# A masked-attention kernel: ScalarE copies every turned pair behind the first group, the loads start at once, and the ends of the first group and of the kernel are reordered

**Profile.** How to read it: one execution, slowest core, us unless ns; L and a number is a source line. 1 busy time by engine, 2 the same in 40 slices (tenths; PEclk the granted TensorE clock), 3 DMA queues, 4 the chain that set the end, 5 groups by cost and what they waited for, 6 DMA issues and landing times.

```text
span 351.7 us, 7943 instructions
## 1 busy us (share of the span) xinstructions
PE 280.9 (80%) x3470; PEld 142.3 (40%) x3470; DVE 296.7 (84%) x356; ACT 253.6 (72%) x216; POOL 40.9 (12%) x45
## 2 busy tenths in 40 slices
PE   1249675779999989999999999999959696667730
PEld 1146454535445544455445445545423232212210
DVE  1780523799988989999999999999999999999944
ACT  1087563399888949999999899999837764646620
POOL 6011110001101000000000310000040000002201
PEclk9998999699999999999999999999999999999985
DMA  7999999999999968887989591000000000000000
GB/s 149 257 207 208 207 207 207 207 208 206 207 175 187 151 101 126 136 131 120 152 140 145 85 173 32 2 3 2 2 0 32 3 0 2 0 2 0 32 0 30
DMA packets 34817, 37.23 MB, mean 106 GB/s; under 512 B 672, under 2 KB 33504, under 8 KB 34784
## 3 DMA queue, kind: packets, MB, share of 16 engines
q0 software_dynamic: 33280, 33.56, 59.0%
q1 hardware_dynamic: 1504, 3.18, 3.2%
HBM read 69.24 MB, written 1.05 MB: 200 GB/s over the span
## 4 chain that ended last, share of the span: by engine, by line
PE 32%; issue 22%; DVE 21%; DMA 13%; ACT 9%; POOL 2%; POOLq 1%; DVEq 0%; ACTq 0%
PE acc L749 12%; DMA raw<-adj_dram 12%; DVE xm L534 10%; PE pairs L698 10%; PE acc L752 6%; DVE wts L542 5%; ACT mask L321 5%; ACT wts L335 3%; PE hist L714 3%; POOL rstd L278 1%; DVE mask L523 1%; PE misc L729 1%; DMA w_sb<-weights_in_dram 1%; ACT drow L351 1%; POOL raw L272 1%
## 5 line engine op out<-in xcount | busy, mean ns | idle before, releaser
L335 ACT ACTIVATE wts<-wts,q_bias 128x1024 f32<-128x1024 f32 x128 | 143.5, 1150 | 45.1 <-DVE wts L542 44.4
L542 DVE SCALAR_TENSOR_TENSOR wts<-pb,q_bend,xm 128x1024 f32<-128x1024 f32 x128 | 160.5, 1279 | 2.0 <-PE acc L752 1.8
L749 PE MATMUL acc<-wts,ent_sb 128*32 128x512 f32 x1024 | 135.4, 601 | 16.8 <-ACT wts L335 13.1
L321 ACT ACTIVATE mask<-pairs 128x2048 bf16<-128x2048 bf16 x53 | 99.0, 1875 | 28.9 <-PE pairs L698 28.9
L698 PE MATMUL pairs<-ident,raw 128*128 128x128 bf16 x1024 | 71.3, 226 | 13.2 <-DMA raw<-adj_dram 10.3
L534 DVE TENSOR_TENSOR xm<-mask,drow 128x2048 bf16<-128x2048 bf16 x64 | 78.1, 1220 | 2.3 <-ACT drow L351 2.3
L752 PE MATMUL acc<-wts,onesf 128*32 128x256 f32 x1024 | 78.6, 379 | 0.0
L698 PEld LDWEIGHTS pairs<-ident,raw 128*128 128x128 bf16 x1024 | 61.6, 102 | 34.3 <-issue 23.0
L752 PEld LDWEIGHTS acc<-wts,onesf 128*32 128x32 f32 x1024 | 33.1, 111 | 77.6 <-issue 77.6
L272 POOL DMA_DIRECT2D raw<-adj_dram x32 | 28.3, 884 | 173.6 <-PE pairs L698 170.9
L749 PEld LDWEIGHTS acc<-wts,ent_sb 128*32 128x32 f32 x1024 | 26.7, 109 | 42.0 <-ACT wts L335 27.9
(11 more groups left out here) (98 smaller groups left out, 101.2 us busy)
## 6 DMA issues: line engine op xcount, KB each, us to landing
raw<-adj_dram POOLq DMA_DIRECT2D x32, 1024.0 KB, 10.5
ent_sb<-ent_blocks_dram SPq DMA_DIRECT2D x1, 1024.0 KB, 7.5
x_sb<-x_dram SPq DMA_DIRECT2D x4, 256.0 KB, 8.6
out_dram<-y SPq DMA_DIRECT2D x4, 256.0 KB, 2.0
w_sb<-weights_in_dram SPq DMA_DIRECT2D x1, 32.5 KB, 2.1
```

The lines of the kernel that those rows point to most:

```text
L321: act.activation(mask[:, i % RING:i % RING + 2, 0:n], pairs[j % 2][:, :, 0:n], ACT.Relu, scale=2.0 ** LIFT).then_inc(act_mask_done, 1)
L335: act.activation(part, part, ACT.Exp, bias=q_bias[:, b:b + 1]).then_inc(w_done, 1)
L542: dve.scalar_tensor_tensor(wts[:, i % SLOTS, 0:n], pb[:, P * TILE0[g]:P * TILE0[g] + n], q_bend[:, b:b + 1], xm[:, i % XS, 0:n], ALU.max, ...
L749: pe.matmul(acc[0][to:to + Q, 0:n], ent_sb[:, b, Q * f:Q * f + Q], part[:, n * k:n * k + n], start=(b == 0), stop=(b == NB - 1))
```

**Old kernel.**

| | us |
|---|---|
| three runs: median (lowest to highest) | 354.25 (353.78 to 355.08) |
| the profiled execution, its time | 353.8 |
| its span in the trace | 351.7 |
| first exponential of the main loop starts | 66.94 |
| last `weigh` ends, ScalarE takes the sums | 336.41 |

**Reference program.**

```python
Wh, We = x @ W, entity_embs @ W
scores = (Wh @ a1)[:, None] + (We @ a2)[None, :]        # p of a row, q of an entity
e = where(scores > 0, scores, 0.2 * scores)
e = where(adj > 0, e, -9e15)
h = softmax(e, axis=1) @ entity_embs + x
y = x + elu(h)
out = (y - mean(y)) / sqrt(var(y) + 1e-5)               # over the 64 features
```

**Modification.**

- **Who copies.** Behind the first group ScalarE copies every pair: the 7 copies of VectorE in group 0's steps become ScalarE's. In the first group VectorE keeps the pairs 9, 11 and 13; of pair 15 ScalarE copies the first block and VectorE the second.
- **Loads.** The first adjacency load no longer waits for the weights. Chunk 7, the last of the first group, becomes two loads of 256 columns; pair 14 needs the first alone, pair 15 both.
- **Decoding.** The bound is now the minimum of two linear functions of the code, with slopes and bases made ahead (five small instructions in the set-up); behind the reduction two instructions stand ahead of `dcol` where four and `empty` stood, and `empty` comes last. VectorE instead of ScalarE copies the first row into `drow`.
- **The end.** VectorE copies the sums of the weights while ScalarE copies the weighted features, the part of ELU that doesn't need the exponential is made while ScalarE takes it (into a free slot of `wts`), and VectorE squares.

The diff, without declarations and unchanged lines:

```diff
 CHUNKS = STEPS // CHUNK
+LATE = NB // CHUNK - 1
...
             g, k = divmod(j, GROUP_PAIRS)
-            return g == 0 and k >= 9 and k % 2 == 1 or g == 1 and k % 3 == 2 or g == 2 and k in (2, 5)
+            return g == 0 and k >= 9 and k % 2 == 1
+        def by_act(j):
+            return j == GROUP_PAIRS - 1 or not by_dve(j)
         def mask_made(engine, j):
-            engine.wait_ge(dve_mask_done if by_dve(j) else act_mask_done, sum(by_dve(k) == by_dve(j) for k in range(j + 1)))
+            if by_act(j):
+                engine.wait_ge(act_mask_done, sum(by_act(k) for k in range(j + 1)))
+            if by_dve(j):
+                engine.wait_ge(dve_mask_done, sum(by_dve(k) for k in range(j + 1)))
...
                     pool.wait_ge(pair_mm, (n - RAWS + 1) * CHUNK // 2)
-                pool.dma_start(raw[:, n % RAWS, 0:SIZES[g], :],
-                               rows(adj, g)[:, :, P * CHUNK * c:P * CHUNK * (c + 1)]).then_inc(adj_in[n % RAWS], 16)
+                first = CHUNK // 2 if n == LATE else CHUNK
+                pool.dma_start(raw[:, n % RAWS, 0:SIZES[g], 0:P * first],
+                               rows(adj, g)[:, :, P * CHUNK * c:P * (CHUNK * c + first)]).then_inc(adj_in[n % RAWS], 16)
+                if n == LATE:
+                    pool.dma_start(raw[:, n % RAWS, 0:SIZES[g], P * first:P * CHUNK],
+                                   rows(adj, g)[:, :, P * (CHUNK * c + first):P * CHUNK * (c + 1)]).then_inc(late_in, 16)
             def deviation(g):
                 n = SIZES[g]
                 pool.wait_ge(var_done, g + 1)
                 pool.tensor_tensor(rstd[:, 0:n], var[:, 0:n], mhalf[:, 0:n], ALU.pow).then_inc(rstd_done, 1)
-            pool.wait_ge(w_in, 16)
...
                 i = 2 * j
-                if by_dve(j):
+                if not by_act(j):
                     return
                 act.wait_ge(pair_mm, j + 1)
                 if i >= RING:
                     act.wait_ge(x_done, (i - RING) // 2 + 1)
                 n = cols(i // NB)
-                act.activation(mask[:, i % RING:i % RING + 2, 0:n], pairs[j % 2][:, :, 0:n], ACT.Relu,
+                k = 1 if by_dve(j) else 2
+                act.activation(mask[:, i % RING:i % RING + k, 0:n], pairs[j % 2][:, 0:k, 0:n], ACT.Relu,
...
                 rows_of_sums = Q * len(fourths(g))
-                act.activation(acc_sb[:, 0:P * half(g)], acc[0][:, 0:P * half(g)], ACT.Copy)
-                act.activation(wsum_sb[0:rows_of_sums, 0:P * fourth(g)], acc[1][0:rows_of_sums, 0:P * fourth(g)],
-                               ACT.Copy).then_inc(acc_free, 1)
+                features_taken = act.activation(acc_sb[:, 0:P * half(g)], acc[0][:, 0:P * half(g)], ACT.Copy)
+                if g + 1 < NG:
+                    act.activation(wsum_sb[0:rows_of_sums, 0:P * fourth(g)], acc[1][0:rows_of_sums, 0:P * fourth(g)],
+                                   ACT.Copy).then_inc(acc_free, 1)
+                else:
+                    features_taken.then_inc(acc_free, 1)
...
             copy_hist(0)
-            take_row(0)
...
             elu(NG - 1)
-            squares(NG - 1)
...
                 dve.wait_ge(q_step, 6)
+                dve.tensor_scalar(key_slope[:, 0:1], qstep[:, :], -1.0, None, ALU.mult)
+                dve.tensor_scalar(key_slope[:, 1:2], qstep[:, :], -ALPHA, None, ALU.mult)
...
                 dve.tensor_scalar(q_bias[:, :], qcol[:, :], shift[:, :], None, ALU.subtract).then_inc(bias_done, 1)
+                dve.tensor_tensor(base_diff[:, :], shift[:, :], qbase[:, :], ALU.subtract).then_inc(shift_step, 1)
+                dve.scalar_tensor_tensor(key_base[:, :], qbase[:, :], -ALPHA, shift[:, :], ALU.mult, ALU.add).then_inc(shift_step, 1)
+                dve.wait_ge(shift_step, 5)
+                dve.tensor_scalar(p_base[:, :], pcol[:, :], ALPHA - 1, base_diff[:, :], ALU.mult, ALU.add).then_inc(shift_step, 1)
             def decode(g):
                 m = SIZES[g]
                 s = slice(TILE0[g], TILE0[g] + m)
-                n = 7 * g
+                n = 5 * g
...
                 dve.wait_ge(st_step, n + 3)
-                dve.tensor_scalar(empty[:, s], st[:, 3, 0:m], 1.0, None, ALU.is_le)
-                dve.tensor_scalar(st[:, 0, 0:m], st[:, 3, 0:m], qstep[:, :], qbase[:, :], ALU.mult, ALU.add).then_inc(st_step, 1)
-                dve.wait_ge(st_step, n + 4)
-                dve.tensor_tensor(st[:, 1, 0:m], st[:, 0, 0:m], pcol[:, s], ALU.add).then_inc(st_step, 1)
+                if g == 0:
+                    dve.wait_ge(shift_step, 6)
+                dve.scalar_tensor_tensor(st[:, 0, 0:m], st[:, 3, 0:m], key_slope[:, 0:1], p_base[:, s], ALU.mult,
+                                         ALU.add).then_inc(st_step, 1)
+                dve.tensor_scalar(st[:, 1, 0:m], st[:, 3, 0:m], key_slope[:, 1:2], key_base[:, :], ALU.mult,
+                                  ALU.add).then_inc(st_step, 1)
                 dve.wait_ge(st_step, n + 5)
-                dve.tensor_scalar(st[:, 2, 0:m], st[:, 1, 0:m], 0.0, 1 - ALPHA, ALU.max, ALU.mult).then_inc(st_step, 1)
-                dve.wait_ge(st_step, n + 6)
-                dve.scalar_tensor_tensor(st[:, 2, 0:m], st[:, 0, 0:m], ALPHA, st[:, 2, 0:m], ALU.mult, ALU.add).then_inc(st_step, 1)
-                dve.wait_ge(st_step, n + 7)
                 if g:
                     dve.wait_ge(row_mm, g)
-                dve.tensor_scalar(dcol[:, 0:m], st[:, 2, 0:m], -1.0, shift[:, :], ALU.mult, ALU.add).then_inc(d_done, 1)
+                dve.tensor_tensor(dcol[:, 0:m], st[:, 0, 0:m], st[:, 1, 0:m], ALU.min).then_inc(d_done, 1)
+                dve.tensor_scalar(empty[:, s], st[:, 3, 0:m], 1.0, None, ALU.is_le).then_inc(empty_done, 1)
+            def take_row(g):
+                dve.wait_ge(row_mm, g + 1)
+                dve.tensor_copy(drow[:, g % 2, 0:cols(g)], row_ps[:, 0:cols(g)]).then_inc(drow_done, 1)
...
                 n = cols(i // NB)
-                dve.tensor_scalar(mask[:, i % RING:i % RING + 2, 0:n], pairs[j % 2][:, :, 0:n], 2.0 ** LIFT, 0.0, ALU.mult,
-                                  ALU.max).then_inc(dve_mask_done, 1)
+                k = 1 if by_act(j) else 0
+                dve.tensor_scalar(mask[:, i % RING + k:i % RING + 2, 0:n], pairs[j % 2][:, k:2, 0:n], 2.0 ** LIFT, 0.0,
+                                  ALU.mult, ALU.max).then_inc(dve_mask_done, 1)
...
+            def finish_last():
+                g = NG - 1
+                n, sums = SIZES[g], Q * len(fourths(g))
+                y_g, e_g, x_gr = y[:, 0:n, :], e[:, 0:n, :], x_sb[:, TILE0[g]:TILE0[g] + n, :]
+                pos = wts[:, 0, 0:n * F].rearrange("p (t f) -> p t f", f=F)
+                dve.wait_ge(w_used, STEPS)
+                dve.wait_ge(turn_sums_mm, g)
+                dve.tensor_copy(wsum_sb[0:sums, 0:P * fourth(g)], acc[1][0:sums, 0:P * fourth(g)]).then_inc(last_wsum, 1)
+                for part in range(4):
+                    finish(g, part)
+                dve.wait_ge(att_done, NG)
+                fin_inc(dve.scalar_tensor_tensor(pos, y_g, 0.0, x_gr, ALU.max, ALU.add))
+                fin_wait()
+                dve.wait_ge(elu_done, NG)
+                fin_inc(dve.scalar_tensor_tensor(y_g, e_g, 1.0, pos, ALU.min, ALU.add))
+                for part in (6, 7):
+                    finish(g, part)
+                dve.wait_ge(centred, NG)
+                dve.tensor_tensor(e_g, y_g, y_g, ALU.mult).then_inc(square_done, 1)
+                for part in (8, 9, 10):
+                    finish(g, part)
...
             decode(0)
+            take_row(0)
...
                         masked(s // 2 + 1)
-            for part in range(11):
-                finish(NG - 1, part)
+            finish_last()
...
                 pe.wait_ge(adj_in[n % RAWS], 16 * (n // RAWS + 1))
+                if j == GROUP_PAIRS - 1:
+                    pe.wait_ge(late_in, 16)
...
                 k = len(fourths(g))
-                pe.wait_ge(acc_free, g + 1)
                 if g + 1 < NG:
+                    pe.wait_ge(acc_free, g + 1)
                     pe.wait_ge(drow_done, g + 2)
                     to = misc
                 else:
+                    pe.wait_ge(last_wsum, 1)
...
                 else:
+                    pe.wait_ge(acc_free, NG)
                     pe.wait_ge(drow_done, NG)
                 for t in range(half(g)):
                     ins = pe.transpose(misc[:, P * t:P * t + P], acc_sb[:, P * t:P * t + P], identf[:, :])
```

8 lines of the change are left out of this document (added).

**After the run.** Faster: a run takes 0.81% less time than it did.

| | before | after |
|---|---|---|
| median (lowest to highest), 5 runs each | 353.82 (353.51 to 355.08) | 351.22 (350.35 to 351.96) |
| profiled execution, its time / span | 353.8 / 351.7 | 351.01 / 348.9 |
| first exponential | 66.94 | 64.86 |
| first copy of the main loop | 70.26 | 68.19 |
| exponent that waited for TensorE (step 10 of group 1) | 156.14 | 155.15 |

The ratio is 0.9919, with a 95% interval of 0.9894 to 0.9944: the changed kernel is faster by 0.8%, 2.6 us by the medians and 2.8 us between the two traces. The changed kernel run again, with its own runs of the kernel before, gave 351.40 and 0.9923 (0.9904 to 0.9942).

The account below looks back on a forecast made before the run. Bounds taken: adjacency transfers up to 58 us, TensorE in group 0, VectorE from 156.14 us. Terms 0 - 0.5 - 1.05 + 1.2 - 1.05 - 1.1 = -2.5 took 353.8 to 351.3, or 351.7 against the median; range 349.6 to 354.1.

Parts of the forecast that it names:

- Loads at once: First adjacency load: issue 2.7 us earlier gains 0, the DMA engines being full; bounds 0.3 lost to 2.7 gained.
- Rival (a): Start of the loads: DMA engines have room (278 GB/s against 207), chunks move up 1.3 us, 350.4 us; chance 0.1.
- The first group: End of the first group: split chunk 7 and shared pair 15 start the last `hist` 0.5 us earlier, ScalarE's list limiting.
- (b): Split chunk 7: a short packet costs as much as a whole one, +3.6 us, 355.3 us; chance 0.1.
- (c): Split chunk 7: the second load's completion, some 2 us, isn't hidden, +1.05 us, 352.7 us; chance 0.08.
- Decoding and the first row: Ahead of the first exponential: shorter decoding gains 0.66 us, the row's copy on VectorE 0.4; together -1.05.
- Seven copies: Group 0: 12.4 us more for ScalarE, less its idle time and overlaps, cost 1.2 us; bounds 0 and 2.5.
- Rival (d): Group 0: ScalarE isn't packed, so the copies cost 2.5 us instead of 1.2, 353.0 us; chance 0.12.
- rival (e): Group 0: ScalarE doesn't become the bound, TensorE keeps its old pace, 350.5 us; chance 0.08.
- One sign that was named: Group 0 in the profile after: TensorE should wait for ScalarE's copies over the 72 us behind the first exponential.
- The later decodings: Groups 1 and 2: the decoding made in each is 0.53 us shorter, together -1.05.
- The end: Behind the last `weigh`: sums on VectorE -0.47 us, ELU beside the exponential -0.73, square +0.07; together -1.1.

Follow-up runs that it names:

- e2: Changed kernel, but the first adjacency load waits for the weights again: 351.33 us, 0.9926 of the kernel before.
- e8: Changed kernel, but all eight chunks of the first group come in two loads each: 351.91 us in a single run.
- e3: Kernel before, with only the seven copies of group 0's steps moved to ScalarE: 354.52 us, ratio 1.0011.
- e5: Changed kernel, but VectorE copies pair 14: 350.68 us, 0.9903 of the kernel before.
- e4: Changed kernel, but chunk 7 is one load again: 352.33 us, 0.9960 of the kernel before.
- e11: Changed kernel, but VectorE copies all of pair 15: 350.61 us, 0.9909 of the kernel before.
- e9: Changed kernel with the old chain of decoding, the first row's copy left on VectorE: 352.34 us, 0.9960 of the kernel before.
- e1: Changed kernel, but the seven copies in group 0's steps are VectorE's again: 350.01 us, 0.9879 of the kernel before.
- e7: Changed kernel with the old end (ScalarE takes both sums and squares, ELU in one chain): 352.00 us, 0.9947 of the kernel before.
- e10: Changed kernel, but ScalarE takes group 2's sums in step 1 of group 3, not step 2: 351.46 us, 0.9932; VectorE's pause in group 3's first steps stayed.
- e6: Changed kernel, but VectorE copies pair 14 and the seven pairs of group 0's steps: 348.45 us, 0.9841 of the kernel before.
- e0: The changed kernel once more, as base for the other runs: 351.40 us, 0.9923 of the kernel before.

**Why the prediction was right, point by point.**

The time lay 0.5 us below the forecast and inside the range, 0.4 of it by the base that moved. Against its own trace the sum was -2.5 and came out -2.84, and each of the six terms came within 0.31 us.

**Loads at once, 0: right.** e2 shows it. The first issue moved by 1.9 us (3.13 to 1.24), not 2.7: the profile has 0.79 us of idle time ahead of it, ended by GpSimd's own sequencer, and why isn't shown. It made no difference. The -0.31 of the table is scatter, and luck for the sum: pair 12 came between 47.35 and 47.99 us over the traces (e8 left out), with the old start at 47.66 (e3), 47.75 (e2) and 47.89 (before). Rival (a) fell with 220 GB/s instead of 278.

**The first group, -0.5: right in its mechanism, 0.26 too small.** The named limit, ScalarE's list, was the one (e5: relieved of pair 14's copy, the stretch is 0.46 shorter). The mis-sized term is the start of pair 14. The forecast had TensorE free 4.3 us behind pair 12; it was after 4.07 (51.65), and all that follows moved up with it. The half copies took 1.03 and 0.69 us, where 1.02 and 0.7 were put. The term held two edits of opposite sign and didn't tell them apart: the split is worth 0.95 (e4), and sharing pair 15 costs about 0.2 (e4, e11).

**Rivals (b) and (c): refuted.** The second half of chunk 7 was never waited for: issued at 31.9 us, it landed 20.9 later, at 52.8, and pair 15 began at 53.46. The margin was 0.6 us and not the 1.05 of the forecast, since TensorE was ready sooner; the whole chunk of the kernel before is seen at 52.96, so the split cost its second half no time that can be seen. The landed rate of short packets, in the changed kernel's stretch with the split chunk (e4 with the whole chunk has 208 there):

```profile
47.50:50.50 3.00, 2.92 (x44) 2.46 (x44) 0.01 (x1) 1.82 (x2) 0.00 (x0) 1.00 1.46 198
```

Over 16 us of such packets in e8 it is also 198 against 207. The trace shows no second 2 us either: pair 15 starts 1.81 us behind pair 14, at TensorE's pitch. The Trainium skill, DMA: Bandwidth & Descriptors, section "Anatomy of one DMA", puts some 2 us beside the bytes of each DMA; for loads queued one behind the other they lay beside the transfer of the next, and 16 loads of 512 KB in e8 cost 4% and not 2 us each.

**Decoding and the first row, -1.05: right, and for the reasons given.** From the start of decoding to the end of `dcol` 0.61 us went (forecast 0.66), behind it 0.41 (0.4), of which 0.07 is the clock named under the table: the copy of the row took VectorE 0.69 where 0.7 was put, within bounds of 0.6 and 1.23. e9 puts the chain alone at 0.62; its 7.23 us against 7.55 in the kernel before leave 0.32 for the row.

**Seven copies, +1.2: right, with 0.96 at `take_acc(0)` and 1.08 at the exponent that waited.** ACT has no gap over 73.30 us, and step 20 came 3.77 us later (some 4 forecast). The overlap of neighbours gave 1.1 where 0.8 was put, which is the difference. Rival (d) would have shown gaps, and rival (e) a stretch of 72.34. One sign that was named is weak: the profile has TensorE wait for a copy only once, for 1.9 us. That ScalarE and not TensorE is the bound rests on ACT's 73.30 of 73.30 and on e3. The statement that VectorE's relief is worth nothing held too: it was relieved of 8.6 us at most, and the exponent still came 1.08 later. The forecast says that the shorter decoding made in group 0 is covered by ScalarE, but it counted this as nothing gained and not as a price of the copies: it is 0.5 us that e1 gets back, so inside the change the copies cost 1.5.

**The later decodings, -1.05: right,** with -0.53 and -0.54, and 0.53 each in e9. ScalarE's wait behind the decoding is 0.61 us instead of 1.13; the timeline of ACT in group 1 of the changed kernel:

```profile
194.93 1.15 ACT L354 ACTIVATE wts<-wts,q_bias 128x1024 f32<-128x1024 f32 x1 [0.61 <-DVE wts L572]
```

**The end, -1.1: right,** -1.13 in the trace and 1.12 in e7's. The median shows less of it, 0.6 to 0.8.

**Missed: +0.36** by the pause of e10. No row of before could show it.

So the sum was right nearly term by term, and the misses (-0.31, -0.26, -0.12, +0.36 and small ones) partly cancel, which is luck: without the pause the trace would have lain 0.7 us from the forecast's sum. The change is four gains of 4.0 us in sum (0.76, 1.01, 1.07 and 1.13) with 1.1 for the copies and 0.36 for the pause against them. e6 leaves both out and adds pair 14: 1.6% below the kernel before, and by the medians 2.8 to 3.0 us below the changed kernel. Between the traces of e0 and e6 lie 3.1 us: 1.50 in the stretch of the copies and 0.13 behind it, 0.45 for pair 14, 0.36 for the pause, and 0.66 that is not of these edits: 0.40 at pair 12, which is scatter, and 0.26 between the last `hist` and the decoding, which is the lower granted clock in e0's trace.
